# Start-up work, mask loads and small steps moved between stages of a four-layer decoder

**Profile.** How to read it: one execution, slowest core, us unless ns; L and a number is a source line. 1 busy time by engine, 2 the same in 40 slices (tenths; PEclk the granted TensorE clock), 3 DMA queues, 4 the chain that set the end, 5 groups by cost and what they waited for, 6 DMA issues and landing times.

```text
span 1785.5 us, 34889 instructions
## 1 busy us (share of the span) xinstructions
PE 1557.7 (87%) x12928; PEld 1113.1 (62%) x12938; DVE 1292.3 (72%) x2876; ACT 1059.9 (59%) x2181; POOL 680.1 (38%) x769
## 2 busy tenths in 40 slices
PE   6688779799998888989998999998989998988875
PEld 5344447577877555767777766665548994655542
DVE  2678862687775887489999667748864448778877
ACT  4488942366774675389889156536764443247755
POOL 3455525588884012365757313220000101601223
PEclk9799979999999998989888999999999999989985
DMA  3200121200000000010000100000000000000000
GB/s 130 109 13 13 38 89 38 58 10 1 1 1 1 2 1 1 4 36 1 1 1 1 57 2 2 2 13 1 2 2 1 1 1 10 3 17 2 2 1 24
DMA packets 14793, 30.96 MB, mean 17 GB/s; under 512 B 1537, under 2 KB 10145, under 8 KB 13857
## 3 DMA queue, kind: packets, MB, share of 16 engines
q1 hardware_dynamic: 13602, 26.63, 4.3%
q0 software_dynamic: 1024, 2.10, 0.4%
HBM read 22.42 MB, written 6.29 MB: 16 GB/s over the span
## 4 chain that ended last, share of the span: by engine, by line
PE 47%; DVE 22%; POOL 11%; issue 10%; ACT 8%; DMA 0%; SPq 0%; DVEq 0%; POOLq 0%; ACTq 0%
PE PS L1328 6%; PE PS L1388 4%; DVE negmax L2633 4%; POOL big L817 4%; PE PS L1645 3%; PE PS L1656 3%; DVE V L3192 3%; POOL big L805 3%; PE PS L1410 3%; ACT big L2141 2%; ACT big L2119 2%; POOL big L813 2%; PE PS L1333 2%; PE PS L1402 1%; DVE V L3196 1%
## 5 line engine op out<-in xcount | busy, mean ns | idle before, releaser
L2119 ACT ACTIVATE big<-PS 128x1024 f32<-128x1024 f32 (+1 forms) x256 | 248.5, 972 | 175.0 <-PE PS L1339 174.2
L2633 DVE TENSOR_REDUCE negmax<-PS 128x4 f32<-128x1024 f32 x192 | 235.1, 1224 | 68.1 <-PE PS L1328 66.9
L701 POOL TENSOR_TENSOR rstd<-veps,mhalf 128x2 f32<-128x2 f32 x72 | 52.0, 722 | 414.1 <-DVE veps L2516 413.7
L1328 PE MATMUL PS<-KS,QS 32*128 32x256 f32 (+1 forms) x1152 | 135.2, 320 | 53.5 <-DVE negmax L2633 39.8
L1328 PEld LDWEIGHTS PS<-KS,QS 32*128 32x128 f32 x1152 | 87.8, 189 | 130.8 <-DVE negmax L2633 90.1
L1388 PE MATMUL PS<-big,V 128*32 128x256 f32 (+1 forms) x2048 | 137.3, 388 | 0.7 <-ACT big L2119 0.4
L1339 PE MATMUL PS<-QS,KS 32*128 32x256 f32 (+1 forms) x1152 | 135.6, 323 | 1.4 <-ACT big L2119 1.4
L727 POOL TENSOR_TENSOR res<-resb,XB 128x256 f32<-128x256 f32 x24 | 17.4, 726 | 284.4 <-ACT resb L2205 284.4
L769 POOL TENSOR_SCALAR KT<-QT 128x1024 f32<-128x1024 f32 x64 | 66.7, 1042 | 70.0 <-DVE QT L2652 68.2
L2652 DVE SCALAR_TENSOR_TENSOR QT<-PS,wint 128x1024 f32<-128x1024 f32 x64 | 77.4, 1221 | 21.3 <-PE PS L1281 20.6
L1339 PEld LDWEIGHTS PS<-QS,KS 32*128 32x128 f32 x1152 | 85.8, 189 | 6.0 <-issue 4.1
(11 more groups left out here) (463 smaller groups left out, 4354.7 us busy)
## 6 DMA issues: line engine op xcount, KB each, us to landing
W<-in_wpack SPq DMA_DIRECT2D x1, 4180.0 KB, 14.1
W<-in_wpack SPq DMA_DIRECT2D x1, 2560.0 KB, 8.8
W<-in_wpack SPq DMA_DIRECT2D x1, 2449.5 KB, 8.3
y_rows<-one_more SPq DMA_DIRECT2D x1, 2048.0 KB, 9.2
masks<-in_mask SPq DMA_DIRECT2D x8, 256.0 KB, 2.8
x_rows<-x_tok SPq DMA_DIRECT2D x16, 128.0 KB, 2.3
W<-in_wpack SPq DMA_DIRECT2D x1, 1538.0 KB, 5.9
x_tok<-in_x SPq DMA_DIRECT2D x1, 1024.0 KB, 4.8
```

What stands on the lines that cost most here:

```text
L1328: mm = nc.tensor.matmul(PS[:, MAXB[half], o], QS[r, bm % 2, tm, j * P:(j + 1) * P], KS[r, bm % 2, tm, k], start=not a.causal, stop=last)
L2119: nc.scalar.activation(PX[:, T % 2, 2 * p:2 * p + 2, 0:cols], PS[:, exp_banks(g)[0]:exp_banks(g)[0] + 2, 0:cols], ACT.Exp, scale=a.scale). ...
L2633: ins = nc.vector.tensor_reduce(negmax[:, h:h + 2, :].rearrange("p h j -> p (h j)"), banks.rearrange("p h (j k) -> p (h j) k", j=2), AX.X, ...
```

**Starting point.**

| what | value |
|---|---|
| median of 3 runs | 1780.21 us (1774.55 to 1787.23) |
| the profiled execution's own time | 1787.23 us |
| its span in the profile | 1785.5 us |
| busy share PE, DVE, ACT, POOL | 87%, 72%, 59%, 38% |
| stretch 77 to 240 us (most of L0x): DVE, ACT busy | 132.00, 143.63 of 163 us |
| granted clock 60 to 77 us, 77 to 240 us | 0.50, 0.95 of full speed |
| first mask DMA of 256 KB, issued at 9.7 us behind the 2048 KB y_rows | 9.1 us to landing |
| median mask DMA | 2.8 us to landing |
| `angles` at the end of L0f, VectorE, first start to last end | 320.41 to 327.87 us |
| `sines` after it, ScalarE, two activations | 326.35 to 327.07 us |

**Computes.**

```python
x = _layernorm(x + _L0_attn_ref(x, head_dim_mask, ...))        # L0a
x = _layernorm(x + _L0_xattn_ref(x, ctx, ctx, mask, ...))      # L0x, masked cross attention, 16 heads
x = _layernorm(x + _L0_ffn_ref(x, ...))                        # L0f, top-2 experts with a capacity
x = _layernorm(x + _L1_attn_ref(x, ...))                       # L1a
x = _layernorm(x + _L1_xattn_ref(x, ctx, ctx, ...))            # L1x
...
x = _layernorm(x + _L2_xattn_ref(x, ctx, ctx, pos, ...))       # L2x, rotated by angles that depend on pos
x = _layernorm(x + _L2_ffn_ref(x, ...))                        # L2f
x = _layernorm(x + _L3_attn_ref(x, ...))                       # L3a
x = _layernorm(x + _L3_xattn_ref(x, ctx, ctx, mask2, ...))     # L3x, key mask
x = _layernorm(x + _L3_ffn_ref(x, ...))                        # L3f, weights quantised to three levels
```

**Change tried.**

- SyncE loads all eight masks in its L0x part, behind the load of L0f's weights; in the kernel before, the first two are asked for in its L0a part.
- `angles` and `sines` run right behind L0a; in the kernel before, at the end of L0f. The copy of `iota` goes with `angles`.
- In the clip stage (L0x), `clear_v` follows `low` at step -5 instead of preceding it at step -8; TensorE turns part 0 of the outputs one step earlier, and the cap before the values; ScalarE copies the cap one step earlier and x between its two exponentials.
- In L1x, L2f and L3x the second `clear_v` moves from step 4 to the prologue.
- In L3x the sums of L3f's weights move from step 3 to step -1, the matmul on them from step 5 to 0, their means from step 6 to 1.

```diff
--- before.py
+++ after.py
@@ -621,12 +621,6 @@
                     a, b = SPAN[g]
                     sp.dma_start(W[:, PLACE[g]:PLACE[g] + b - a], wpack[:, a:b]).then_inc(loaded(g)[0], 16)
 
-            def load_masks(first, last):
-                for i in range(first, last):
-                    if i:
-                        sp.wait_ge(sem("t_cap"), i)
-                    sp.dma_start(mask_i[:, :, :], mask_in[:, 2 * i:2 * i + 2, :]).then_inc(sem("mask_in"), 16)
-
             load("const")
             load(STAGES[0])
             sp.dma_start(hdm_i[:, :], hdm_in).then_inc(small_loaded, 16)
@@ -644,7 +638,6 @@
                     sp.wait_ge(consts, EARLY)
                     sp.dma_start(y_rows.rearrange("(p a) d -> p (a d)", p=P).rearrange("p (a c) -> p a c", c=512),
                                  zeros.unsqueeze(1).broadcast_to([P, 8, 512])).then_inc(sem("L0f_rows"), 16)
-                    load_masks(0, 2)
                 if s == "L0f":
                     sp.dma_start(wint[:, :], wint_in).then_inc(sem("wint_loaded"), 16)
                     sp.wait_ge(sem("L0f_added"), 32 * E)
@@ -656,7 +649,10 @@
                     for p in (0, 32, 96):
                         sp.dma_start(misc[p:p + 1, 0:1088], misc[64:65, 0:1088]).then_inc(small_loaded, 16)
                 if s == "L0x":
-                    load_masks(2, B)
+                    for i in range(B):
+                        if i:
+                            sp.wait_ge(sem("t_cap"), i)
+                        sp.dma_start(mask_i[:, :, :], mask_in[:, 2 * i:2 * i + 2, :]).then_inc(sem("mask_in"), 16)
                     for b in range(B):
                         sp.wait_ge(*x_ready("L0f", b))
                         for rows in x_half:
@@ -1440,7 +1436,7 @@
                     elif not a.rope or g:
                         scores(g, g - a.lag)
                     def outputs_of(part):
-                        if (b := due(g, a.out_at + (0 if a.clip else part))) is not None:
+                        if (b := due(g, a.out_at + part - a.clip)) is not None:
                             turn_outputs(b, part)
 
                     def turns_of_outputs():
@@ -1463,16 +1459,15 @@
                                     turn_unit(b, k)
 
                     if a.clip:
-                        outputs_of(0)
                         outputs_of(1)
                         turns_of_outputs()
                         units_of()
                         if (b := due(g, X_AT)) is not None:
                             turn_x(b)
+                        if (b := due(g, CAP_AT)) is not None:
+                            turn_cap(b)
                         if g % 2 and 0 <= (g - a.values_at) // 2 < 4 * B:
                             values((g - a.values_at) // 2)
-                        if (b := due(g, CAP_AT)) is not None:
-                            turn_cap(b)
                         if g == PAIRS * B + 2:
                             logit_turns(0, 4)
                         elif g == PAIRS * B + 4:
@@ -1480,6 +1475,7 @@
                             logit_turns(8, 12)
                         elif g == PAIRS * B + 6:
                             logit_turns(12, 14)
+                        outputs_of(0)
                         if g == PAIRS * B + 6:
                             logits(0, 4)
                         elif g == PAIRS * B + 8:
@@ -1512,12 +1508,12 @@
                             stream_on(EXPB[0], 8)
                         if g < 0:
                             pass
-                        elif n == "L3x" and g == 5:
+                        elif n == "L3x" and g == 0:
                             pe.wait_ge(sem("L3f_wsum"), 1)
                             nc.tensor.matmul(PS[:, OUTB, 0:3], onesf[:, :], rts[:, 4, 0:3], start=True, stop=True)\
                               .then_inc(sem("L3f_wmean_psum"), 1)
                         elif g < PAIRS - (1 if a.rope else 0):
-                            if n == "L3x" and g > 5:
+                            if n == "L3x":
                                 pe.wait_ge(sem("L3f_wmean"), 1)
                             if a.rope and g == 4:
                                 pe.wait_ge(sem("t_V"), at("t_V", 1))
@@ -2214,7 +2210,7 @@
                     if a.clip:
                         if 0 <= g - 1 < PAIRS * B:
                             clip_exponentials(g - 1, 0)
-                        if (b := due(g, CAP_AT + 1)) is not None:
+                        if (b := due(g, CAP_AT)) is not None:
                             copy_cap(b)
                     else:
                         if (b := due(g, a.project_at + (-1 if a.rope else 1))) is not None:
@@ -2228,7 +2224,7 @@
                             outputs((g - 1 - a.values_at) // 2)
                     if a.rope and (b := due(g, TURN_ROT_AT)) is not None:
                         copy_rot(b)
-                    if not a.clip and (b := due(g, TURN_X_AT if a.rope else X_AT)) is not None:
+                    if (b := due(g, TURN_X_AT if a.rope else X_AT)) is not None:
                         copy_x(b)
                     if a.clip and (b := due(g, a.project_at + 1)) is not None:
                         high(b)
@@ -2240,8 +2236,6 @@
                         copy_y(b)
                     if a.clip and 0 <= g - 1 < PAIRS * B:
                         clip_exponentials(g - 1, 1)
-                    if a.clip and (b := due(g, X_AT)) is not None:
-                        copy_x(b)
                     if a.clip and g == PAIRS * B + 3:
                         logit_copy(0, 4, 1)
                     elif a.clip and g == PAIRS * B + 5:
@@ -2272,7 +2266,6 @@
                                                    PS[:, (GA, GB)[e % 2] + c // 2, (c % 2) * S:(c % 2 + 1) * S],
                                                    ACT.Gelu_apprx_tanh, bias=w(f"{n}_b1", 4 * e + c, 4 * e + c + 1))
                     ins.then_inc(sem(f"{n}_h"), 1)
-                sines()
 
             def L2f():
                 n = "L2f"
@@ -2485,6 +2478,8 @@
                     turned_stage(ATTNS[s])
                 else:
                     wide_stage(ATTNS[s])
+                if s == STAGES[0]:
+                    sines()
 
 
         @block.vector
@@ -2769,11 +2764,10 @@
                             outputs(b)
                     if not a.rope and (b := due(g, a.project_at + 1)) is not None:
                         low(b)
-                    if g == (X_AT if a.clip else a.project_at + (2 if a.rope else 1)):
+                    if g == a.project_at + (2 if a.rope else 1):
+                        clear_v(0)
                         if not a.clip:
                             line.step(nc.vector.memset(SH[:, :, :, :, :], 0.0))
-                        clear_v(0)
-                    if g == (X_AT if a.clip else a.project_at + 2 if a.rope else 4):
                         clear_v(1)
                     for u in range(2):
                         if a.clip and (b := due(g, a.unit_at[u] + 1)) is not None:
@@ -2793,9 +2787,9 @@
                                 dve.wait_ge(x_done, base[n] + b)
                             moments(line, None)
                         if n == "L3x":
-                            if g == 3:
+                            if g == -1:
                                 L3f_weight_sums()
-                            elif g == 6:
+                            elif g == 1:
                                 L3f_weight_means()
                             elif g == PAIRS * B:
                                 L3f_ternary(0)
@@ -2829,6 +2823,7 @@
                     line.step(nc.vector.tensor_scalar(r[3], r[3], shift, 3.1415925, ALU.add, ALU.min))
                     line.step(nc.vector.tensor_scalar(r[c], r[3], -3.1415925, None, ALU.max))
                 dve.sem_inc(sem("angles"), 1)
+                line.did(nc.vector.tensor_copy(iota_b, route("iota")))
                 line.did(nc.vector.tensor_copy(mask_rowb[64:65, :], mask_row))
                 nc.vector.tensor_scalar(kmaskb[64:65, :], kmask[:, :], 0.0, MASKED, ALU.is_equal, ALU.mult)\
                   .then_inc(sem("angles"), 1)
@@ -2910,7 +2905,6 @@
                 def for_chunks(t):
                     return t.unsqueeze(2).broadcast_to([P, 2 * NT, 16])
 
-                line.did(nc.vector.tensor_copy(iota_b, route("iota")))
                 line.did(nc.vector.memset(keep_on, 1.0))
                 line.wait()
                 line.did(nc.vector.memset(by_expert(keep_on)[:, :, 0:1], 0.0))
@@ -2995,7 +2989,6 @@
                         copy_x(e + 2)
                     copy_y(e)
 
-                angles()
                 moments_of_rows(0)
                 normalise_rows(0)
 
@@ -3472,6 +3465,8 @@
                     turned_stage(ATTNS[s])
                 else:
                     wide_stage(ATTNS[s])
+                if s == STAGES[0]:
+                    angles()
 
 
 def pack(inputs):
```

**After the run.** Change in run time: +0.81%.

The changed kernel took 1792.86 us (median of 12 runs, 1783.11 to 1802.65) against 1779.59 us for the kernel before (12 runs): a ratio of 1.0081 with a 95% interval of 1.0058 to 1.0103, that is 10 to 18 us more. The profiled execution took 1785.0 us (span 1782.9), less than eleven of the twelve, and the one of before, 1787.23 us, more than ten of the other eleven. So the two spans say nothing of the change. Stages have to be compared one by one, with their clock.

The account below looks back on a forecast made before the run. It took L0x's prologue and VectorE's first steps in L1x, L2f and L3x to set the time where the change acts: 1780.2 + 12 - 0.3 - 4 = 1788 us, 8 in 10 between 1779 and 1799.

Parts of the forecast that it names:

- The mask queues behind the weights: L0x's prologue: the first mask, issued behind L0f's 4180 KB, lands near 75.4 us; first clip at 82.5, 12 us later.
- Angles and sines hidden inside that wait: L0x's prologue: with angles and sines behind L0a, the path reaches the clip near 79 us, inside the mask wait.
- Their leaving L0f: L0f: angles and sines moved out bring about 0.3 us, as its rows come back from DRAM at the same time.
- Nothing gives this back: After L0x's late first clip: the 12 us stay in full, because L0x is a barrier for L0f.
- The steady loop of L0x counted as 0, within 4 us: Steady L0x: moved turns and copies fall into ScalarE's slack, busy 143.6 of 163 us; 0, 4 us either way.
- The forecast's rival: L0x: cap ahead of values and x between exponentials stall ScalarE 1.5 us per batch, 1800 us; over 1% slower 0.16.
- Clears and sums, 4 us less: Clears and weight sums moved into prologues: 1 us less each for L1x and L2f, 2 us less for L3x.

**Why the prediction held, and where a step of it failed.**

The measured outcome: 0.81% slower (0.58 to 1.03%), because the first cross attention, L0x, got longer (193.0 to 206.1 us in the two profiles), for two reasons. Its first clip comes 20.7 instead of 10.1 us after the stage before it ends, because start-up work and the first mask now wait there. And its loop of 64 clips takes 166.5 us, where the same kernel with the loop's old order takes 159.1, in one profile each, with a clock that differs. At equal clock (below) the first is worth 7.5 us or more and the second 7.2. A gain of about 5 us, from clears and sums moved into prologues, stands against the two.

Most of the spread between the runs of a kernel is the clock's. Over 208 runs of ten kernels one straight line fits the time against the mean granted clock of the run, 13 us less for 0.01 more, and leaves a scatter of 2.5 us; the runs of the kernel before on two chips agree on it to 0.2 us. An estimate from that line, each kernel against the kernel before at equal clock, with half the width of its 95% interval:

| what differs from the kernel before | runs | us at equal clock |
|---|---|---|
| the whole change | 39 | +10.7 (1.0) |
| mask loads | 9 | +7.8 (1.8) |
| angles and sines | 12 | +6.0 (1.5) |
| both of these | 12 | +7.5 (1.5) |
| the rest: L0x's order, clears, sums | 12 | -0.4 (1.6) |
| clears and sums | 12 | -4.3 (1.5) |
| the whole change, with L0x's old order | 12 | +3.6 (1.5) |
| that, with the cap turned ahead of the values | 12 | +5.7 (1.5) |
| the whole change, with the cap behind the values | 12 | +6.0 (1.5) |

An edit that itself lowers the clock is priced too low here. A prologue 10 us longer at half clock takes 0.0025 off the mean of a run, about 3 us by the same line, so the late start costs between 7.5 and 11 us.

**The mask queues behind the weights: right.** The forecast was 14.6 us from issue to landing and a first clip 12 us late; it was 12.9 us and 10.6 late (the weights took 12.7 instead of 14.1). The Trainium skill, page "DMA: Bandwidth & Descriptors", section "Queues, rings and completion order", says that on each DMA engine descriptors are consumed in ring order. The trace fits that: 12.9 us behind 4180 KB against a median of 2.8.

**Angles and sines hidden inside that wait: right.** The forecast had their path reach the clip near 79 us. With them moved alone the first clip started at 78.7, 8.4 us late, with the mask loads moved alone 10 us late, with both 10.2. Either undone alone brings the first clip 2 us or less forward, and the times at equal clock agree: 7.8, 6.0 and 7.5 us. Their leaving L0f was to bring 0.3 us; L0f took 126.9 us after 127.5, but between 127.4 and 134.0 in the other profiles, so that isn't shown. What the forecast left out is the second table load of ScalarE, 1.28 us between the first clip and the first exponential.

**"Nothing gives this back": too strong.** The clock stands at 1.2 GHz in the prologue, where TensorE is busy 6.4 of 20.7 us, and on into the first batch of the loop. The first batches of the kernel with clears and sums moved, of the one with mask loads and angles moved, and of the changed kernel with the cap behind the values (the number before the last two is the clock):

```profile
69.58:91.09 21.51, 17.45 (x114) 7.71 (x112) 13.69 (x18) 18.58 (x20) 10.86 (x10) 0.67 0.22 89
```

```profile
79.48:99.15 19.67, 14.84 (x114) 7.17 (x112) 13.78 (x18) 18.59 (x21) 10.87 (x10) 0.78 0.05 15
```

```profile
82.20:103.40 21.20, 17.15 (x114) 7.35 (x112) 13.77 (x17) 18.75 (x20) 10.88 (x10) 0.68 0.04 14
```

With the early start and the old order the first batch took 20.8 to 21.5 us at 0.67 to 0.68, in three profiles. With the late start it took 19.1 to 19.7 us at 0.78 to 0.80 in five profiles, but 21.0 and 21.2 at 0.68 in two. So 1 to 2 us come back in some executions and nothing in others. In the least disturbed profiles the loop takes 161.1 us with the early and 159.1 with the late start, L0x 189.0 and 197.6 us: 8.6 of the 10.2 us stay. In the time the two moves gave 1.0026 (0.9993 to 1.0059), up to 10 us.

**The steady loop of L0x counted as 0, within 4 us: the step that failed.** The argument was that ScalarE has slack. The wait that costs is TensorE's. With the cap turned ahead of the values it waits 1.27 us for the normed outputs, six times in the loop, and the values and the next scores start later for it; with the values first it waited 0.94 us there, for an exponential. A batch of 8 clips takes 21.13 us instead of 20.83 at full clock, and one with a lower clock 22.8 instead of 21.8. Putting the loop's order back took the time from 1.0081 to 1.0022 (0.9988 to 1.0055), L0x from 206.1 to 198.2 us, and the time at equal clock down by 7.2 us (1.6 either way). With the cap alone put back behind the values the time was 1.0036 (1.0010 to 1.0063) and the batch 20.83 us; with the old order and the cap alone ahead of them, 1.0019 (0.9996 to 1.0041) and 20.96 us. At equal clock the cap alone costs 2.1 us (2.0 either way), the other edits of the order alone 2.4 (2.0), all together 7.2: more together than apart, but at the edge of the noise. The forecast's rival was a stall of ScalarE of 1.5 us in each batch, where x is copied between two exponentials. ScalarE does wait there for x to be turned, 0.47 us in five batches, and no longer where the cap alone is put back; so that wait comes with the cap's place.

**Clears and sums, 4 us less: right.** Moved alone they gave 0.9972 (0.9943 to 1.0002), 5 us, and 4.3 us (1.5 either way) at equal clock. In L3x 1.2 us of the forecast 2 are seen by the sixth maximum. That L1x and L2f gained 1 us each isn't seen apart from the clock.

By the traces of L0x and that ratio the sum is 8.6 + 7.9 - 5 = 11.5 us; measured were 14.3 (10 to 18). At equal clock it is 7.5 + 7.2 - 4.3 = 10.4 against 10.7; as the 7.2 are themselves a part of the 10.7, the test of this sum is the kernel with the old order, 3.6 us where 7.5 - 4.3 gives 3.2. The forecast of 8 us was low by the loop's order. That it came as near as it did was in part luck: the late start was put 3 us too high, against the 7.9 us that were put at nothing.

What stays open: the order's 7.9 us in L0x are 7.4 us of loop and 0.5 of first clip, and of the 7.4 only six times 0.3, or 1.8 us, are the wait at full clock. The second batch of the loop takes longer too, 21.84 us instead of 20.46 at full clock with the early mask, and no run shows why. The rest is batches with a lower clock: one such batch costs 1.0 us in the middle of a loop in the old order and 1.7 in the new. In the profiles with cap and outputs both moved the loop had three of them behind the first batch; with the old order 3, 2, 2, 0, 0, 0, 0. So the order may bring them on, but one profile a kernel doesn't show it. With mask and angles early the ratios show no mark of the same order (0.9977 with it, 0.9972 without). At equal clock it costs 3.9 us (2.0 either way) there. A part of the difference to 7.2 is seen: with the early mask the order's later clears bring the first clip forward, to 8.6 us after the stage before ends instead of 10.1, and with the late mask, which is waited for anyway, they don't (20.7 and 20.2).

**What to carry to other kernels.**

An engine that takes its work in program order pays for a wait with all that stands behind it: put the work that is ready first (the values) ahead of the work that still waits for another engine (the cap), and look for the slack of that engine, not of the busiest one. A small transfer that the next stage needs first goes ahead of the large one for the stage after it; and where two late starts lie side by side, undoing one of them brings almost nothing. And where the mean clock of a run is on record, compare kernels at equal clock: here that cut the scatter of the times from 6 us to 2.5 and showed five losses that the ratios, with their intervals, left open.

**What the runs showed of the hardware.**

- Stages of the same code differ by the granted clock from one execution to the next: L1a and L1x took 355.7 and 348.7 us at a mean of 0.95 and 0.98, with no edit in them. Kernels 0.5% apart can't be told by one span: the runs of the kernel before spread from 1768 to 1794 us, and over all kernels a run with 0.01 more of mean clock was 13 us shorter.
- In one batch of the changed kernel (mean clock 0.93) the 16 value matmuls that follow the 1.27 us wait took 3.50 us instead of 1.93.
- The switch of ScalarE's table cost 1.3 us here: the load started 0.02 us after the copy ahead of it and the exponential 0.02 us after the load. The Trainium skill, page "ScalarE: Activation LUTs", section "What ACT_TABLE_LOAD costs", states about 1283 ns for the load, which agrees, and 1380 ns of drain beside it, which isn't seen here.
